# A third of W2's product summed with the operands swapped, and the last exponents spread by TensorE

## The edit

W2's product no longer sums whole rows of 768. Features 0 to 511 are summed as before, four blocks of targets with one bank each. Features 512 to 767 are summed with W2 as the stationary operand and 512 targets as the moving one, in banks 1 and 4; at the end of a half they are copied to SBUF, turned back by 8 transposes, and put into the same banks. Blocks 1 and 3 then hold their last 256 features ahead of the first 512, and their logits use a vector in that order. In the last stage the turned sums go first, then blocks 0 and 1, the turning back, and blocks 2 and 3.

The second half's exponents of the second layer went to DRAM and came back spread over the partitions. Now TensorE spreads them with 8 transposes after the sixth source block of the first half, and ScalarE copies them out. Earlier, the spreading of the first stage's exponents is issued later than the load of the next row.

```diff
+            def project_turned(u, k):
+                g = u * FB + k
+                pe.wait_ge(w2_lo, g + 1)
+                pe.wait_ge(h_lo, g + 1)
+                first, final = u % H == 0 and k == 0, u % H == H - 1 and k == FB - 1
+                if first and u:
+                    pe.wait_ge(rows_out, 10)
+                for j in range(2):
+                    fs = slice(CW + j * P, CW + (j + 1) * P)
+                    last = split_products(nc, banks[1 + 3 * j][:, :], (w2h[:, g % 3, fs], w2l[:, g % 3, fs]), (hh[:, g % 3, :], hl[:, g % 3, :]),
+                                          first, final, grouped=False)
...
+            def project_direct(u, k, blocks):
...
+                for c in blocks:
                     bs = slice(c * P, (c + 1) * P)
-                    for lo, hi in pieces(c):
-                        last = split_products(nc, block_rows(c)[:, lo:hi], (hh[:, g % 3, bs], hl[:, g % 3, bs]), (w2h[:, g % 3, lo:hi], w2l[:, g % 3, lo:hi]),
-                                              first and (c % 2 == 0 or lo > 0), final, grouped=False)
+                    last = split_products(nc, direct(c)[:, :], (hh[:, g % 3, bs], hl[:, g % 3, bs]), (w2h[:, g % 3, 0:CW], w2l[:, g % 3, 0:CW]),
+                                          first, final, grouped=False)
...
+            def turn_back(part):
+                for c in range(HNB):
+                    for j in range(2):
+                        last = nc.tensor.transpose(rest(c)[:, j * P:(j + 1) * P], part(c, j), ident[:, :])
+                return last
...
                 gather(u, 1)
+                if u == H:
+                    pe.wait_ge(rows_out, 6)
+                    turn_back(lambda c, j: rows[c // 2][:, c % 2, CW + j * P:CW + (j + 1) * P]).then_inc(rows_turned, 1)
                 gather(u, 2)
...
-                    for p in range(2):
-                        project(u, 4, (p,))
-                        project(u, 5, (p,))
+                    project_turned(u, 4)
+                    project_turned(u, 5)
+                    project_direct(u, 4, (0, 1))
+                    project_direct(u, 5, (0, 1))
+                    pe.wait_ge(rows_out, 12)
+                    turn_back(lambda c, j: turned[:, j, c * P:(c + 1) * P]).then_inc(pair_full, 1)
+                    project_direct(u, 4, (2, 3))
+                    project_direct(u, 5, (2, 3))
...
+                if s == NB - 3:
+                    pe.wait_ge(e_done, LATER + NB)
+                    for k in range(2):
+                        pe.wait_ge(expo2_step, 11 + k)
+                        for c in range(HNB):
+                            last = spread(banks[7 - k], c, expo2[:, 1, k, c:c + 1])
+                        last.then_inc(expo2_full, 1)
...
-            sp.dma_start(expo2_d.rearrange("k p -> p k"), expo2[:, 1, :, :].rearrange("p k c -> p (k c)"), allow_slow_non_contiguous=True).then_inc(expo_saved, 16)
-            sp.wait_ge(expo_saved, 16 * (U + 1))
             sp.wait_ge(ex_done, U * FB)
-            sp.dma_start(expo_row[:, :, :].rearrange("p k n -> p (k n)"), expo2_d.rearrange("k p -> (k p)").partition_broadcast(P)).then_inc(expo_in, 16)
...
-                            act.wait_ge(expo_in, 16 * (U + 1))
+                            for k in range(2):
+                                act.wait_ge(expo2_full, 3 + k)
+                                nc.scalar.copy(expo_row[:, k, :], banks[7 - k][:, :]).then_inc(row_out, 1)
+                            act.wait_ge(row_out, 3)
```

More of the change, by code:

```diff
@@ L90, in gnn_resnorm @@
         logits2_d = nc.dram_tensor("logits2_scratch", [HNB, P], F32, kind="Internal").ap()
-        expo2_d = nc.dram_tensor("expo2_scratch", [2 * HNB, P], F32, kind="Internal").ap()
         h2_d = nc.dram_tensor("h2_scratch", [N, D], F32, kind="Internal").ap()
@@ L132, in graph_and_layers @@
     x, gat_w1, gat_w2 = t["x"], t["gat_w1"], t["gat_w2"]
-    logits2_d, expo2_d, x1_d = t["logits2_d"], t["expo2_d"], t["x1_d"]
+    logits2_d, x1_d = t["logits2_d"], t["x1_d"]
     x1, sxh, sxl, ch = t["x1"], t["sxh"], t["sxl"], t["ch"]
@@ L241, in graph_and_layers @@
     mask2 = put("mask2", 120832, [P, NB, N], BF16)
+    a2_turned = [put("a2_turned0", 24576, [P, D], F32), put("a2_turned1", 12288, [P, D], F32)]
+    turned = put("turned", 28672, [P, 2, HALF], F32)
     edges_in, rows_ready, const_g, const_v, const_c = (sem(n) for n in ("edges_in", "rows_ready", "const_g", "const_v", "const_c"))
@@ L274, in graph_and_layers @@
     pair_full, rows_out = sem("pair_full"), sem("rows_out")
+    turn_full, rows_turned, a2_turned_in = sem("turn_full"), sem("rows_turned"), sem("a2_turned_in")
     rows_saved = [sem(f"rows_saved{i}") for i in range(2)]
@@ L297, in block_rows, with direct, rest, row_parts @@
         return psum[:, at:at + D]
-    def pieces(c):
-        return ((0, CW), (CW, D)) if c % 2 == 0 else ((0, D - CW), (D - CW, D))
+    REST = D - CW
+    def direct(c):
+        return banks[3 * (c // 2) + 2 * (c % 2)]
+    def rest(c):
+        return banks[3 * (c // 2) + 1][:, (c % 2) * REST:(c % 2 + 1) * REST]
+    def row_parts(c):
+        return ((0, 0, D),) if c % 2 == 0 else ((0, REST, CW), (CW, 0, REST))
     LOGITS2 = [(b, 0) for b in range(HNB)] + [(b, 1) for b in range(HNB)] + [(HNB, 0), (HNB + 1, 0), (HNB, 1), (HNB + 1, 1)] + \
@@ L443, in _ @@
                         save_exponents(0)
+                        load_row(1)
+                    if (q, b) == (6, 3):
                         spread_exponents(0)
-                        load_row(1)
                     if (q, b) == (6, 6):
@@ L482, in _ @@
                         for i in range(2):
-                            sp.wait_ge(rows_out, 2 * i + 2)
+                            sp.wait_ge(rows_out, 9 + i)
                             sp.dma_start(h2_d[i * 2 * P:(i + 1) * 2 * P, :].rearrange("(b p) f -> p b f", p=P), rows[i][:, :, :]).then_inc(rows_saved[i], 16)
@@ L510, in load_x @@
                 sp.dma_start(x1[:, i * HNB:(i + 1) * HNB, :], x[i * HALF:(i + 1) * HALF, :].rearrange("(b p) f -> p b f", p=P)).then_inc(x_in[i], 16)
+            sp.wait_ge(a_full, U * FB)
+            for k, name in enumerate(("gat_a_src2", "gat_a_dst2")):
+                vector = t[name].rearrange("a c -> (a c)")
+                sp.dma_start(a2_turned[k][:, 0:REST], vector[CW:D].partition_broadcast(P)).then_inc(a2_turned_in, 16)
+                sp.dma_start(a2_turned[k][:, REST:D], vector[0:CW].partition_broadcast(P)).then_inc(a2_turned_in, 16)
             sp.wait_ge(w2_lo, U * FB)
@@ L514, in _ @@
             load_x(0)
-            sp.wait_ge(expo2_step, 12)
-            sp.dma_start(expo2_d.rearrange("k p -> p k"), expo2[:, 1, :, :].rearrange("p k c -> p (k c)"), allow_slow_non_contiguous=True).then_inc(expo_saved, 16)
-            sp.wait_ge(expo_saved, 16 * (U + 1))
             sp.wait_ge(ex_done, U * FB)
-            sp.dma_start(expo_row[:, :, :].rearrange("p k n -> p (k n)"), expo2_d.rearrange("k p -> (k p)").partition_broadcast(P)).then_inc(expo_in, 16)
             load_x(1)
@@ L677, in head_high, with leave_direct, leave_turned, leave_rest @@
                 nc.scalar.activation(hh[:, g % 3, :], he[:, g % 2, :], ACT.Identity, bias=minus_one[:, 0:1]).then_inc(h_hi, 1)
-            def leave(i):
-                for c in range(2):
-                    nc.scalar.copy(rows[i][:, c, :], block_rows(2 * i + c)).then_inc(rows_out, 1)
+            def leave_direct(c):
+                nc.scalar.copy(rows[c // 2][:, c % 2, 0:CW], direct(c)[:, :]).then_inc(rows_out, 1)
+            def leave_turned():
+                for j in range(2):
+                    for i in range(2):
+                        nc.scalar.copy(rows[i][:, :, CW + j * P:CW + (j + 1) * P],
+                                       banks[1 + 3 * j][:, 2 * i * P:(2 * i + 2) * P].rearrange("p (c n) -> p c n", c=2)).then_inc(rows_out, 1)
+            def leave_rest(i):
+                act.wait_ge(rows_turned, 1)
+                nc.scalar.copy(rows[i][:, :, CW:D], banks[1 + 3 * i][:, :].rearrange("p (c f) -> p c f", c=2)).then_inc(rows_out, 1)
             def sum_high(v):
@@ L701, in _ @@
                     act.wait_ge(c_used, H * FB)
-                    leave(0)
+                    leave_direct(0)
+                    leave_direct(1)
                 if more:
@@ L709, in _ @@
                 if u == H:
-                    leave(1)
+                    leave_turned()
+                    leave_direct(2)
+                    leave_direct(3)
                 if more:
@@ L716, in _ @@
                     weight_high(v, 1)
+                if u == H:
+                    leave_rest(0)
+                    leave_rest(1)
                 if u == 0:
@@ L769, in late_high @@
             def late_high(c):
-                nc.scalar.copy(gh[1][:, c, 0:D], block_rows(c)).then_inc(g_hi, 1)
+                for to, at, n in row_parts(c):
+                    last = nc.scalar.copy(gh[1][:, c, to:to + n], block_rows(c)[:, at:at + n])
```

(68 more changed lines are left out.)

## The computation

```python
h = (x @ W1).reshape(n, 8, 768)                 # first layer, 8 heads
e = exp(leaky_relu(alpha_s[src] + alpha_d[dst]) - max)
a = segment_sum(h[src] * (e / denom[dst]), dst) + b1
h2 = elu(a) @ W2                                # 6144 features -> 768
logits2 = h2 @ a_src2, h2 @ a_dst2              # second layer, 1 head
out = segment_sum(h2[src] * softmax_over_edges, dst) + b2
x = layernorm(x + out)                          # then the graph convolution
```

## The kernel as it stood

| | before |
|---|---|
| median of 3 runs | 1705.73 us |
| the profiled execution, its own time | 1709.86 us |
| its span | 1708.1 us |
| TensorE matmul busy | 1669.3 us (98%), 8101 instructions |
| VectorE busy | 1207.5 us (71%) |
| ScalarE busy | 785.0 us (46%) |
| W2's product, matmuls | 2304, some 260 us busy in each of its three lines, mean 337 to 339 ns (two widths together) |
| gather's matmuls (512 wide) | 2304, 299 us busy in each of its three lines, mean 389 to 390 ns |

### Its profile

The page is one execution under the profiler, slowest core; times in us unless marked ns, Lnnn a source line. Parts: engine busy times, 40 slices in busy tenths (PEclk is TensorE's granted clock), DMA queues, the critical chain, the costliest instruction groups (busy, mean ns, idle before and its releaser), DMA issues. The chain is left out here.

```text
span 1708.1 us, 22702 instructions
## 1 busy us (share of the span) xinstructions
PE 1669.3 (98%) x8101; PEld 1418.6 (83%) x8101; DVE 1207.5 (71%) x2346; ACT 785.0 (46%) x1245; POOL 154.5 (9%) x126
## 2 busy tenths in 40 slices
PE   7999999999999999999999999999999999899998
PEld 6688888788878888888888888888888888888898
DVE  8844456554698887887788688877886758686447
ACT  5233322222455654555556546545554535554340
POOL 0022212221210000000000000000000000022003
PEclk9999999999999999999999999999999999999999
DMA  4155564875663864576566557655754543423122
GB/s 169 46 185 185 191 196 141 203 256 182 193 215 136 205 171 127 182 194 151 179 185 167 190 142 222 149 129 180 194 150 155 204 158 75 114 96 102 56 84 102
DMA packets 135939, 271.64 MB, mean 159 GB/s; under 512 B 25226, under 2 KB 84244, under 8 KB 123284
## 3 DMA queue, kind: packets, MB, share of 16 engines
q1 hardware_dynamic: 134676, 267.03, 51.6%
q0 software_dynamic: 1152, 3.15, 1.0%
HBM read 209.75 MB, written 60.40 MB: 158 GB/s over the span
## 5 line engine op out<-in xcount | busy, mean ns | idle before, releaser
L41 PE MATMUL psum<-ph,hc 128*128 128x512 f32 x768 | 299.8, 390 | 2.2 <-DVE pl L984 1.2
L42 PE MATMUL psum<-pl,hc 128*128 128x512 f32 x768 | 298.9, 389 | 0.0
L43 PE MATMUL psum<-ph,hc 128*128 128x512 f32 x768 | 298.9, 389 | 0.0
L923 DVE CUSTOM_DVE_ANT_0 junk<-psum,a_bc 128x512 bf16<-128x512 f32 (+1 forms) x256 | 130.0, 555 | 189.7 <-ACT st L602 174.2
L41 PE MATMUL psum<-w2h,hh 128*128 128x512 f32 (+1 forms) x768 | 260.6, 339 | 0.0
L42 PE MATMUL psum<-w2l,hh 128*128 128x512 f32 (+1 forms) x768 | 260.4, 339 | 0.0
L43 PE MATMUL psum<-w2h,hl 128*128 128x512 f32 (+1 forms) x768 | 259.2, 337 | 0.0
L41 PE MATMUL psum<-wh,xTh 128*128 128x512 f32 x570 | 223.8, 393 | 3.7 <-POOL wl L549 3.7
L42 PE MATMUL psum<-wl,xTh 128*128 128x512 f32 x570 | 222.5, 390 | 0.0
L43 PE MATMUL psum<-wh,xTl 128*128 128x512 f32 x570 | 222.4, 390 | 0.0
L602 ACT CAST st<-psum 128x512 fp32r<-128x512 f32 x96 | 56.4, 587 | 281.6 <-PE psum L43 255.2
(11 more groups left out here) (273 smaller groups left out, 2831.9 us busy)
## 6 DMA issues: line engine op xcount, KB each, us to landing
hc<-h_scratch SPq DMA_DIRECT2D x96, 1024.0 KB, 5.8
h_scratch<-st SPq DMA_DIRECT2D x96, 512.0 KB, 3.1
w2r<-in_L_gnn_W SPq DMA_DIRECT2D x96, 384.0 KB, 7.2
wr<-in_L_gnn_W SPq DMA_DIRECT2D x12, 1536.0 KB, 8.5
gwr<-in_L_gnn_W SPq DMA_DIRECT2D x24, 384.0 KB, 3.4
row_bc<-logits_scratch SPq DMA_DIRECT2D x16, 512.0 KB, 13.2
expo_bc<-expo_scratch SPq DMA_DIRECT2D x16, 512.0 KB, 6.2
xr<-in_x SPq DMA_DIRECT2D x2, 1536.0 KB, 8.3
```

The costliest lines, as they stand in the source:

```text
L41: nc.tensor.matmul(out, sh, mh, start=first, stop=False, skip_group_check=not grouped)
L42: nc.tensor.matmul(out, sh, ml, start=False, stop=False, skip_group_check=not grouped)
L43: return nc.tensor.matmul(out, sl, mh, start=False, stop=last, skip_group_check=not grouped)
L923: nc.vector.tensor_tensor_reduce(out=junk[:, s % 2, 0:hi - lo], in0=banks[n % 6][:, lo:hi], in1=a_bc[q % 2][:, k, lo:hi], scale=1.0, scala ...
```

## A guess before measuring

The prediction took TensorE, busy 98% of the span, as the bound nearly everywhere. Its terms -4 + 1.1 + 2.5 - 6 gave about -6.5 us, so 1699 us, range 1691 to 1705.

## Measured

The edit saved 1.0% of the run time.

The kernel after takes 1687.61 us (median of 4 runs, 1686.97 to 1689.82) beside 1705.49 us of the kernel before in the same comparison: a ratio of 0.9898, 95% interval 0.9881 to 0.9915, or 17.9 us less. The forecast was 1699 us and 1691 to 1705: the direction was right, the gain 2.8 times the forecast one.

A forecast was written before the change was run, and what follows sets the result against it.

The forecast's parts named there:

- W2's product: In the 96 blocks of W2's product: 18 matmuls of 0.23 us make 4.14 us instead of 4.20, about -5 us, taken as -4.
- That allowance: In W2's product: about -5 us cut to -4, because the other 512-wide matmuls of that half are slightly slower.
- The exponents of the second layer: Second layer: transposes and two copies replace the DRAM round trip; 5.5 us idle and part of the clock, less 1 us: -6.
- Eight transposes: Turning back at the ends of W2's product: 8 transposes twice, some 1.1 us each time; +1.1 us in the sum.
- The end of the last stage: Last stage of W2's product: first rows complete later, six logits back to back behind; costs about 2.5 us including its transposes.
- the turning back in the middle: At the half's end: ScalarE's copies should be done before the next gather block ends.
- the feared other side of 1709 us: Whole kernel: the case in which it ends slower, at about 1709 us; chance of slower 0.06.
- the wide matmuls at 0.235 us: Slower case, W2's product: 512-wide matmuls run at 0.235 us in the new order, +3 us.
- the waits at the two turns: Slower case, both turns: TensorE waits some 3 us for ScalarE's copies.
- Its terms of +3, +3 and -3 us: Slower case: 512-wide matmuls at 0.235 us, waits for ScalarE's copies at both turns, and exponents giving back only 3 us.

## Looking back

### Why the prediction was right about the sign and wrong about the size

**The main cause: W2's product, whose new pace was mis-sized.** This is the step that failed. The prediction took 0.23 us for each of the 18 new 512-wide matmuls, the pace that it read between narrow matmuls in the kernel before, and so 4.14 us for a block where 4.20 stood before. That is 5.8 us over 96 blocks; it wrote "about -5" and took 4 us in all, because others of the old wide matmuls were slower still. That allowance went the wrong way: their slowness came from the narrow ones and left with them. In a stream of wide ones alone they start 0.227 us apart: a block took 4.080 us after and 4.193 before (medians), 96 x 0.113 = 10.8 us. The pace could have been read before the change, from the gather in the timeline of the kernel before, where 15 steps from start to start take 3.40 us:

```profile
1409.00 0.39 PE L43 MATMUL psum<-ph,hc 128*128 128x512 f32 x1
...
1412.40 0.39 PE L43 MATMUL psum<-ph,hc 128*128 128x512 f32 x1
```

About 0.06 us of a block is the fixed time (twelve narrow matmuls in 1.424 us, the six wide ones that replace them in 1.362), and about 0.05 us is what narrow matmuls do to the wide ones behind them: 234, 236 and 229 ns instead of 227 for the next three. With the turned matmuls cut into halves of 256, operands and places unchanged, a block took 4.180 us and the kernel 7.6 us more, so it is the width, with the number of matmuls that comes with it. With W2's product put back alone the kernel took 10.0 us more; of these, the timelines give 11.1 in the stages of gather and product, less 2.5 at their end, and 1.3 ahead of the gather, which that edit doesn't touch.

The Trainium skill, page "TensorE: Matmul & The Clock Gate", section "Back-to-back issue gap", gives N / 2.4 + 2.5 ns for a single matmul of N columns at full clock, and says that this is too little at small N, where it leaves out the loading of weights, and too much at large N, where consecutive matmuls overlap; from the formula one would estimate 216 ns at 512 columns and 109 at 256. The traces show 227 and 120, 11 ns more on both, so at 512 columns it is too little here as well. The 131 ns at 512 columns that the same section gives for a sustained stream is not seen here.

**A term that was left out: the early order of the queue.** The prediction named only two of the three things that the change does, and so put the third, the later spreading of the first stage's exponents, at nothing without a reason. The kernel before asked, right behind the store of the first stage's exponents, for a load that waits for it; all later transfers of that queue stood 11.4 us, ScalarE lacked buffers, and TensorE waited 3.3 us and ran at 0.94 of its clock for 30 us. Putting this order back alone cost 4.1 us; making the move alone in the kernel before won 4.8 (ratio 0.9972, 0.9963 to 0.9980).

**The exponents of the second layer: right.** The forecast was 6 us for a round trip of 17, because TensorE has other products to sum meanwhile and gains only its idle time and the clock. Putting the round trip back alone cost 5.1 us, with a wait of 4.2 us and a clock of 0.83 over 20 us.

**The costs: right.** Eight transposes were put at 1.1 us and took about 0.9. The end of the last stage was said to cost 2.5 us, since six logits run back to back behind the turning back; from the first matmul behind the last gather to the second layer's first product the traces show 25.2 us after and 22.7 before. The clock falls there after, 0.66 over 5 us: TensorE waits 1.6 and 0.6 us for logits, and then has only single short matmuls to do. It is a small part at most: a version of the kernel after with the product's matmuls in another order (halves of 256 columns, in four runs) kept the full clock there, with the same waits, and took 25.2 us too. TensorE did not wait at the turning back in the middle, as forecast.

**The sum.** -10.8 for the product, + 0.9 and + 2.5 for its costs, - 5.1 for the exponents and - 4.1 for the early order make -16.6 us, for a measured -17.9. The 1.3 us between them are within the spread of one kernel's runs (2.9 us for the kernel after) and are not followed further. On the feared other side of 1709 us, the wide matmuls at 0.235 us came from the same misreading, since that was the pace behind narrow ones; the waits at the two turns did not appear. Its terms of +3, +3 and -3 us give 1709 from the time before only if the costs of 3.6 us, which the forecast's sum has, are left out.

### What to carry to other kernels

Where TensorE is the limit, count a product by the pace of matmuls in a uniform stream, and look for that pace elsewhere in the same trace: here the gather beside it had a median of 227 ns from start to start, before and after. A matmul of 256 columns cost 120 ns where half a wide one is 113.5, and slowed the next wide ones, so exchanging the operands to make all of them 512 wide paid even with transposes and copies at the ends. An in-order queue that waits for a slow small transfer holds up everything behind it: put other work between a store and the load that needs it, and look for short waits in the whole span, not only where the change is large.

### What the runs showed of the hardware that was not expected

A wide matmul is slowed by narrow ones ahead of it, and recovers over about five: 234, 236, 229, 232, 231, then 227 ns (the kernel after with its turned matmuls cut into halves of 256). The first narrow one behind wide ones takes 113 ns and the next 119 to 120. What in the engine keeps this state the runs don't show.

The clock fell to 1.2 GHz, half of its full level, in spans without any long wait: in the kernel after just behind waits of 1.6 and 0.6 us with a few matmuls between and behind them. A version of the kernel after with its turned matmuls in halves of 256 columns, in four runs a block, had waits of 1.6, 0.6 and 1.5 us in the same stretch, and the clock stayed at 1.00. It is also not the same in each run: near 530 us both runs of the kernel after have one wait of 2.4 us, and the clock in the window from 525 to 540 us was 1.00 in one and 0.89 in the other.
